# Cross-attention with a linear feed-forward: x loaded behind the third weight chunk, the reciprocal deviation applied to the query groups

### What does this kernel compute?

```python
D, H, DK = 512, 16, 32
def layernorm(x): m, v = mean(x), var(x); return (x - m) / sqrt(v + 1e-5)

def attention(Q, C, mask):                      # x: (4, 1024, 512), ctx: (4, 2048, 512)
    q, k, v = heads(Q @ W_q.T + b_q), heads(C @ W_k.T + b_k), heads(C @ W_v.T + b_v)
    s = where(mask == 0, -inf, einsum('bhqd,bhkd->bhqk', q, k) / sqrt(DK))
    return merge(softmax(s) @ v) @ W_o.T + b_o

x = x + attention(layernorm(x), ctx, mask)      # mask keeps only the padding positions
h = layernorm(x) @ weight @ aux_weight1 @ aux_weight2
out = x + tanh(h + bias)
```

### What does the change do?

x is loaded in two halves, ahead of the fourth chunk of w1 and w2 instead of ahead of the third. The constants shrink from 128 rows to 16. wv is requested only when the rows to gather are known, and w3 and the output bias behind the small row transfers. GpSimd issues two gathers ahead of w2's last low part and two behind it. The rows of x are only centred before the transpose. The reciprocal deviation is turned into a row by four matmuls of a matrix of ones with a scaled identity; VectorE multiplies each query group by that row as it leaves PSUM. The queries move to banks 4 to 7 and the context's transposes to banks 0 to 3; the four groups of the query product are split in a high and a low part and ordered anew. ScalarE rounds x's transposes ahead of most of wq, and VectorE writes the gather's row numbers between the moments of x's two halves.

```diff
--- before.py
+++ after.py
@@ -42,17 +42,16 @@
 Q_PARTS, K_PARTS = (0, 1, 0), (0, 0, 1)
 
 
-C_P, C_BEFORE, C_SLOT, C_FIRST, C_ONES, C_TILE, NCONST = 0, 1, 17, 33, 161, 289, 290
+C_BEFORE, C_SLOT, C_FIRST, C_ONES, C_TILE, NCONST = 0, 16, 32, 160, 288, 289
 
 
 def constants():
 
-    c = np.zeros((P, NCONST), np.float32)
-    c[:, C_P] = np.arange(P)
+    c = np.zeros((NT, NCONST), np.float32)
     t = np.arange(NT)
     c[:NT, C_BEFORE:C_BEFORE + NT] = t[:, None] < t[None, :]
     c[:NT, C_SLOT:C_SLOT + NT] = t[None, :]
-    c[:NT, C_FIRST:C_FIRST + P] = t[:, None] * P
+    c[:NT, C_FIRST:C_FIRST + P] = t[:, None] * P + np.arange(P)[None, :]
     c[:NT, C_ONES:C_ONES + P] = 1.0
     c[:NT, C_TILE] = t
     return c
@@ -105,6 +104,7 @@
 
         x_sb = at("x_sb", [P, QT, D], F32, r_qst)
         qst_hi, qst_lo = split("qst", [P, HG, NQ], r_qst)
+        qst_raw = at("qst_raw", [P, HG, NQ], F32, r_qst + 8 * KB)
         a_hi, a_lo = split("a", [P, HG, NQ], r_qst)
 
         w12_hi, w12_lo, w12_raw = weight("w12", r_w12)
...
@@ -132,6 +132,7 @@
 
         r_v = region(8 * KB)
         xn, vals = at("xn", [P, QT, D], F32, r_v), at("vals", [P, GT, D], F32, r_v)
+        rstd_diag, rstd_rows = at("rstd_diag", [P, QT, P], F32, r_v), at("rstd_rows", [P, NQ], F32, r_v + 2 * KB)
 
         r_bo = region(2 * KB)
         bo_b = at("bo_b", [P, D], F32, r_bo)
...
@@ -312,8 +315,10 @@
                              .rearrange("p a (b c) -> p (a b) c", c=P), mT_lo[:, :].bitcast(F32)).then_inc(m_rows, 16)
 
             for kc in range(KC):
-                if kc == 2:
-                    sp.dma_start(x_sb[:, :, :], x.rearrange("(t p) d -> p t d", p=P)).then_inc(x_in, 16)
+                if kc == KC - 1:
+                    for half in range(2):
+                        sp.dma_start(x_sb[:, 2 * half:2 * half + 2, :],
+                                     x[half * 2 * P:(half + 1) * 2 * P, :].rearrange("(t p) d -> p t d", p=P)).then_inc(x_in[half], 16)
                 sp.dma_start(w1_raw[:, kc, :], w1[:, kc, :]).then_inc(w12_in[kc], 16)
                 sp.dma_start(w2_raw[:, kc, :], w2[:, kc, :]).then_inc(w12_in[kc], 16)
                 if kc == 0:
@@ -323,16 +328,15 @@
             sp.dma_start(wq_raw[:, :, :], wq).then_inc(wq_in, 16)
             sp.dma_start(bqkv_c[:, :], bqkv).then_inc(bqkv_in, 16)
             sp.dma_start(wk_raw[:, :, :], wk).then_inc(wk_in, 16)
+            sp.wait_ge(rows_ready, 2)
             sp.dma_start(wv_raw[:, :, :], wv).then_inc(wv_in, 16)
-            sp.dma_start(bo_b[:, :], bo.partition_broadcast(P)).then_inc(bo_in, 16)
-            sp.dma_start(w3_raw[:, :, :], w3).then_inc(w3_in, 16)
-
             sp.wait_ge(ones_set, 3)
             sp.wait_ge(p12_ps, KC)
             sp.dma_start(ks[MAX_ROW:MAX_ROW + 2, :, :].bitcast(F32).rearrange("p h (a n) -> p (h a) n", n=P),
                          less_rows[:, :].unsqueeze(1).to_broadcast([2, H * GT, P])).then_inc(ks_rows, 16)
-            sp.wait_ge(rows_ready, 2)
             mask_in_rows(0)
+            sp.dma_start(w3_raw[:, :, :], w3).then_inc(w3_in, 16)
+            sp.dma_start(bo_b[:, :], bo.partition_broadcast(P)).then_inc(bo_in, 16)
             for m in range(2):
                 stack_q(m)
             sp.wait_ge(ctxT_ps, GT)
@@ -515,27 +519,55 @@
 
 
             pe.wait_ge(xT_h, QT)
-            for m in range(HG):
-                cols = slice(m * P, (m + 1) * P)
-                pe.wait_ge(p12_raw, m + 1)
-                for left, right in ((wq_hi, xT_hi), (wq_hi, xT_lo), (wq_lo, xT_hi)):
+            pe.wait_ge(wq_h, 1)
+
+            def query_high(m):
+                pe.wait_ge(xT_l, m + 1)
+                for right in (xT_hi, xT_lo):
                     if right is xT_lo and m == 0:
                         pe.wait_ge(xT_l, QT)
                     for kc in range(KC):
-                        if left is wq_lo and m == 0:
-                            pe.wait_ge(wq_l, kc + 1)
-                        ins = M.matmul(ps[:, m, :], left[:, kc, cols], right[:, kc, :], start=left is wq_hi and right is xT_hi and kc == 0,
-                                       stop=left is wq_lo and kc == KC - 1)
+                        if m == 0:
+                            pe.wait_ge(wq_h, kc + 1)
+                        M.matmul(ps[:, 4 + m, :], wq_hi[:, kc, m * P:(m + 1) * P], right[:, kc, :],
+                                 start=right is xT_hi and kc == 0, stop=False)
+
+            def query_low(m):
+                for kc in range(KC):
+                    if m == 0:
+                        pe.wait_ge(wq_l, kc + 1)
+                    ins = M.matmul(ps[:, 4 + m, :], wq_lo[:, kc, m * P:(m + 1) * P], xT_hi[:, kc, :], start=False, stop=kc == KC - 1)
                 ins.then_inc(q_ps, 1)
-                if m >= 1:
-                    for j in ((0, 1), (2, 3), ())[m - 1]:
-                        pe.wait_ge(ctx_in[j], 16)
-                        transposes(4 + j, lambda c: ctx_sb[:, j, c * P:(c + 1) * P]).then_inc(ctxT_ps, 1)
+
+            def transpose_ctx(j):
+                pe.wait_ge(p12_raw, j + 1)
+                pe.wait_ge(ctx_in[j], 16)
+                transposes(j, lambda c: ctx_sb[:, j, c * P:(c + 1) * P]).then_inc(ctxT_ps, 1)
+
+            query_high(0)
+            query_high(1)
+            pe.wait_ge(diag_ready, QT)
+            pe.wait_ge(ones_set, 3)
+            for t in range(QT):
+                ins = M.matmul(ps[:, 7, t * P:(t + 1) * P], ones[:, :].bitcast(F32), rstd_diag[:, t, :], start=True, stop=True)
+            ins.then_inc(rstd_ps, 1)
+            query_low(0)
+            query_low(1)
+            transpose_ctx(0)
+            transpose_ctx(1)
+            query_high(2)
+            query_low(2)
+            transpose_ctx(2)
+            transpose_ctx(3)
+            pe.wait_ge(rstd_done, 1)
+            query_high(3)
+            query_low(3)
 
             pe.wait_ge(wk_l, KC)
             pe.wait_ge(ctxT_l, GT)
             for m in range(HG):
                 cols = slice(m * P, (m + 1) * P)
+                pe.wait_ge(q_raw, m + 1)
                 product(4 + m, lambda kc: (wk_hi[:, kc, cols], wk_lo[:, kc, cols]),
                         lambda kc: (ctxT_hi[:, kc, :], ctxT_lo[:, kc, :])).then_inc(k_ps, 1)
             def one_pass(n):
@@ -545,8 +577,6 @@
                 if n < V_PASSES:
                     if n == 0:
                         pe.wait_ge(wv_l, KC)
-                    if n % BANK_PASSES == 0:
-                        pe.wait_ge(q_l, bank + 1)
                     left, right = ((ctxT_hi, wv_hi), (ctxT_hi, wv_lo), (ctxT_lo, wv_hi))[which]
                 else:
                     if n == V_PASSES:
@@ -677,11 +707,11 @@
 
             def high_ctx(j):
                 act.wait_ge(ctxT_ps, j + 1)
-                high(ctxT_hi[:, :, j * P:(j + 1) * P], ps[:, 4 + j, :].rearrange("p (a c) -> p a c", c=P), ctxT_h)
+                high(ctxT_hi[:, :, j * P:(j + 1) * P], ps[:, j, :].rearrange("p (a c) -> p a c", c=P), ctxT_h)
 
             def high_q(m):
-                act.wait_ge(q_ps, m + 1)
-                A.activation(qst_hi[:, m, :], ps[:, m, :], ACT.Identity, bias=bq_c[:, m:m + 1]).then_inc(q_h, 1)
+                act.wait_ge(q_raw, m + 1)
+                A.activation(qst_hi[:, m, :], qst_raw[:, m, :], ACT.Identity, bias=bq_c[:, m:m + 1]).then_inc(q_h, 1)
 
             def values(k, j):
 
...
@@ -726,34 +753,46 @@
                     act.wait_ge(p12_mean, 1)
                 A.activation(w12_hi[:, m, :], w12_raw[:, m, :], ACT.Identity, bias=minus_mean[:, m:m + 1]).then_inc(p12_h, 1)
 
-            raw_p12(0)
-            raw_p12(1)
-            for t in range(QT):
+
+            def high_xT(t):
                 act.wait_ge(xT_ps, t + 1)
                 high(xT_hi[:, :, t * P:(t + 1) * P], ps[:, 4 + t, :].rearrange("p (a c) -> p a c", c=P), xT_h)
-            raw_p12(2)
-            raw_p12(3)
+
+            def high_wv(kc):
+                act.wait_ge(wv_in, 16)
+                high(wv_hi[:, kc, :], wv_raw[:, kc, :], wv_h)
+
+            high_xT(0)
+            high_xT(1)
+            act.wait_ge(wq_in, 16)
+            high(wq_hi[:, 0, :], wq_raw[:, 0, :], wq_h)
+            high_xT(2)
+            high(wq_hi[:, 1, :], wq_raw[:, 1, :], wq_h)
+            high_xT(3)
+            for kc in range(2, KC):
+                high(wq_hi[:, kc, :], wq_raw[:, kc, :], wq_h)
+            for m in range(KC):
+                raw_p12(m)
+            act.wait_ge(rstd_ps, 1)
+            high(rstd_rows[:, :], ps[:, 7, :], rstd_done)
             act.wait_ge(wk_in, 16)
             for kc in range(KC):
                 high(wk_hi[:, kc, :], wk_raw[:, kc, :], wk_h)
             act.wait_ge(bqkv_in, 16)
             high_q(0)
-            act.wait_ge(wv_in, 16)
-            for kc in range(2):
-                high(wv_hi[:, kc, :], wv_raw[:, kc, :], wv_h)
             high_q(1)
             high_ctx(0)
             high_ctx(1)
-            for kc in range(2, KC):
```

(93 more changed lines are left out.)

### What does the profiler show before the change?

The page is one execution under the profiler, slowest core; times in us unless marked ns, Lnnn a source line. Parts: engine busy times, 40 slices in busy tenths (PEclk is TensorE's granted clock), DMA queues, the critical chain, the costliest instruction groups (busy, mean ns, idle before and its releaser), DMA issues.

```text
span 165.7 us, 2059 instructions; the slowest of 8 cores (163.4 to 165.7 us)
## 1 busy us (share of the span) xinstructions
PE 148.6 (90%) x736; PEld 98.2 (59%) x736; DVE 109.7 (66%) x214; ACT 79.1 (48%) x121; POOL 79.7 (48%) x52
## 2 busy tenths in 40 slices
PE   0669886993999999999999999999999989999991
PEld 0537665682888888878864434345433326888890
DVE  0517996143254567777797856758699896699862
ACT  3121478862655322122258968448478962211341
POOL 1002679998660000004993997969849640000081
PEclk9995999999999999999999999999999999999999
DMA  4979998999909996535025000000000002000015
GB/s 129 141 168 365 316 338 210 198 297 163 211 27 232 227 262 210 211 67 191 0 32 229 0 0 0 4 4 0 0 4 2 2 4 67 8 2 0 0 63 190
DMA packets 8976, 18.95 MB, mean 114 GB/s; under 512 B 1394, under 2 KB 2306, under 8 KB 8322
## 3 DMA queue, kind: packets, MB, share of 16 engines
q1 hardware_dynamic: 8642, 17.73, 40.4%
q0 software_dynamic: 320, 1.05, 2.1%
HBM read 11.24 MB, written 1.05 MB: 74 GB/s over the span
## 4 chain that ended last, share of the span: by engine, by line
PE 63%; DMA 15%; POOL 5%; SPq 5%; issue 5%; DVE 3%; ACT 2%; POOLq 0%
PE ps L559 13%; PE ps L410 10%; DMA ctx_sb<-in_ctx,rows_i 10%; PE ps L393 7%; PE ps L395 7%; PE ps L394 7%; PE ps L439 7%; PE ps L429 5%; DMA w_raw<-in_w 5%; PE ps L447 4%; DVE m_run L973 3%; POOL sums L858 3%; SPq L318 3%; POOL ctx_sb L834 2%; SPq L317 2%
## 5 line engine op out<-in xcount | busy, mean ns | idle before, releaser
L973 DVE TENSOR_REDUCE m_run<-ps 128x1 f32<-128x512 f32 x64 | 44.0, 692 | 16.9 <-PE ps L410 16.3
L698 ACT ACTIVATE prob<-ps 128x1024 f32<-128x1024 f32 x32 | 31.3, 1023 | 12.4 <-PE ps L429 12.0
L858 POOL TENSOR_TENSOR sums<-prob 128x2048 f32<-128x2048 f32 x7 | 32.1, 4589 | 10.4 <-ACT prob L698 10.4
L410 PE MATMUL ps<-ks,qs 97*128 97x512 f32 x64 | 26.7, 420 | 0.4 <-DVE m_run L973 0.4
L429 PE MATMUL ps<-qs,ks 99*128 99x512 f32 x64 | 20.3, 411 | 0.0
L410 PEld LDWEIGHTS ps<-ks,qs 97*128 97x128 f32 x64 | 11.9, 187 | 13.7 <-DVE m_run L973 10.1
L841 POOL TENSOR_TENSOR wf_lo<-wf_raw,wf_hi 128x512 fp32r<-128x512 f32 x4 | 5.1, 1291 | 28.4 <-ACT wf_hi L670 28.4
L439 PE MATMUL ps<-prob,vals 128*32 128x512 f32 x128 | 17.0, 604 | 0.0
L899 POOL TENSOR_TENSOR y_out<-y_out,x 128x512 f32<-128x512 f32 x3 | 3.9, 1295 | 23.9 <-ACT y_out L817 23.9
L429 PEld LDWEIGHTS ps<-qs,ks 99*128 99x128 f32 x64 | 11.3, 189 | 6.6 <-ACT prob L698 3.2
L471 PE MATMUL ps<-w_hi 128*128 128x512 f32 x16 | 6.1, 520 | 7.5 <-ACT w_hi L670 7.5
(11 more groups left out here) (135 smaller groups left out, 325.6 us busy)
## 6 DMA issues: line engine op xcount, KB each, us to landing
w_raw<-in_w SPq DMA_DIRECT2D x8, 256.0 KB, 8.0
x_sb<-in_x SPq DMA_DIRECT2D x1, 1024.0 KB, 11.2
wq_raw<-in_wq SPq DMA_DIRECT2D x1, 1024.0 KB, 10.3
wk_raw<-in_wk SPq DMA_DIRECT2D x1, 1024.0 KB
wv_raw<-in_wv SPq DMA_DIRECT2D x1, 1024.0 KB
w_raw<-in_w SPq DMA_DIRECT2D x1, 1024.0 KB, 27.5
qs<-qst_hi SPq DMA_DIRECT2D x4, 256.0 KB, 8.0
ks<-kst_hi SPq DMA_DIRECT2D x4, 256.0 KB, 3.8
```

Source lines behind the costliest of these rows:

```text
L410: M.matmul(ps[:, 4 + turn % 2, :], qs[0:MASK_ROW + 1, h, qt * P:(qt + 1) * P], ks[0:MASK_ROW + 1, h, :], start=True, stop=True).then_inc(n ...
L698: A.activation(prob[:, u % 4, 2 * half:2 * half + 2, :], ps[:, 2 * half:2 * half + 2, :], ACT.Exp, scale=SCALE).then_inc(exp_done, 1)
L858: G.tensor_tensor(sums[:, pair % 2, :, :], prob[:, u % 4, :, :], prob[:, u % 4 + 1, :, :], ALU.add).then_inc(sum_done, 1)
L973: V.tensor_reduce(dst, ps[:, 4 + turn % 2, :], AX, ALU.max).then_inc(nat_done, 1)
```

### What were the times without the change?

| | before |
|---|---|
| median of 3 runs | 166.78 us (166.33 to 168.35) |
| the profiled execution's own time | 167.57 us |
| its span, slowest core | 165.7 us |
| spans of all cores | 163.4 to 165.7 us |
| granted TensorE clock of the cores | 0.979 to 1.0 |
| PE busy | 148.6 us, 90% of the span |
| DVE, ACT, POOL busy | 109.7, 79.1, 79.7 us |
| transferred | 18.95 MB |

### What happened to the run time?

Change in run time: +5.8%.

The changed kernel takes 176.16 us (median of 4 runs, 175.18 to 177.34) where the kernel before takes 167.56 us (median of 4 runs, 166.33 to 170.02; three of them are those of the table of before). The ratio is 1.058, 95% interval 1.045 to 1.071: slower by almost 6%. Ratios here compare only runs in which no die of the chip was slowed at a lower clock, so a ratio need not be the quotient of two medians.

A forecast was written before the change was run, and what follows sets the result against it. Bound by a chain of transfers and TensorE for the first 44 us, TensorE almost never idle after; 2.4 us before the key product plus 0.6 us before the query product gave 3.0 us, 166.8 to 163.8 us, range 161.5 to 166.6.

The forecast's parts named there:

- Four VectorE multiplies that are not on TensorE's chain.: Query groups, before the key product: four added VectorE multiplies, counted as small work that does not delay TensorE.
- The deviation no longer stands ahead of the centred rows.: Before the query product: 2 us of small steps no longer precede the centred rows, but two other operations do.
- The clock: Ahead of 27.3 us: earlier feeding brings TensorE to its fast pace earlier, giving back up to 2 us.
- The context: Between first query matmul and key product: earlier gathers remove TensorE's waits for the gathered context, 2.6 us.
- the sum's 2.4: Gain between first query matmul (27.3 us) and key product (44.3 us): 3.4 us idle, less about 1 us added work.
- The added work: Four added 128-column matmuls, about 1 us, plus four VectorE multiplies held to be off TensorE's chain.
- Ahead of the query product: Before 27.3 us: perhaps 1 us held at the fourth chunk, up to 2 us back from faster pace; 0.6 us gained.
- The way to the other side: w2's and w1's last low parts 2 us later, key product at 45 us or more, about 168 us; over 2% slower: 0.05.

### Why was the prediction wrong?

The prediction said 163.8 us, a gain of 3.0 us; the kernel takes 176.16 us, 5.8% more than before. The main cause is contention between VectorE and GpSimd: the change put VectorE operations that read both tensors from SBUF on TensorE's chain, at the time when GpSimd makes the weights' low parts. They were held up until a running GpSimd operation ended: steps of 0.16 us took up to 1.28 us. TensorE waited for VectorE twice, 3.1 and 2.4 us, and ran 5.3 and 3.0 us at half clock behind those waits. Half of the slow stretches is lost time, so the two stalls come to about 9.7 us (an estimate), where the medians differ by 8.6. With GpSimd started only behind the last low part of x's transpose, and the scaled queries written back to PSUM, all the change's work still there and both stalls gone, the kernel took 167.12 us, 1.010 times the kernel before (interval 0.999 to 1.021): the loss is gone to within the measurement.

Point by point:

- "Four VectorE multiplies that are not on TensorE's chain." This step failed. The multiplies themselves took 0.68 us each, but they left the queries in SBUF, and the rounding behind them then took 1.33, 1.33 and 1.6 us beside GpSimd where it had taken 0.75 with the query in PSUM. In VectorE's program the context's low parts, which the key product needs, stand behind these roundings. TensorE waited 2.4 us. Writing the multiplied queries back to PSUM and rounding them from there, with nothing else changed, brought the time from 176.16 to 172.73 us (ratio to the kernel before 1.035 instead of 1.058) and that wait to 0.2 us.
- "The deviation no longer stands ahead of the centred rows." True, but the prediction did not ask where its steps went: between the low parts of x's transpose, the last of which TensorE needs for its first query group. Counted at the 0.16 us that such a step takes alone they cost little; on the slowest core four of the nine took 1.28, 0.68, 1.19 and 1.19 us behind the low part of wq that GpSimd was making, and the last low part of x was ready at 33.7 us. With GpSimd held back and every step left in place they took 0.15 to 0.16 us, and the time fell from 176.16 to 172.05 us (ratio 1.026).
- The clock. The prediction counted on a clock that rises earlier and had no term for one that falls. Behind the first wait TensorE ran 5.3 us at a granted clock of 0.50, for work that would take half of that, 2.65 us, at full clock (an estimate from the ratio of the two clocks); behind the second it lost 1.5 us of 3.0 in the same way. The price of a wait is the wait and the slow stretch behind it; the sum had only room for the wait.
- The context. Forecast: the waits for it, 2.6 us, go, against about 1 us for four added matmuls. That makes 1.6 us; the sum's 2.4 is all 3.4 us of TensorE's idle time less the 1 us, so it also counted 0.7 us of wait for the low part of wq, for which it named no reason. Both kinds of wait went, the second by luck. The 2.6 us are those of the slowest core; the mean of the cores was 1.4. With x normalised in full ahead of its transpose again and the rest of the change in place, the stretch from the first query matmul to the first key matmul took 13.2 us on every core, where it had taken 15.3 in the mean.
- The added work. With both stalls removed this stretch took 15.5 us, so applying the deviation to the queries costs 2.3 us of it, not 1. The four matmuls take about 1 us, as forecast. TensorE waits another 0.6 to 0.8 us for the scaled identities that they read, which VectorE makes beside GpSimd.
- Ahead of the query product. Forecast: 0.6 us gained, from a wait of 1 us at the fourth chunk against a clock that rises earlier. Measured: the wait for w2's last low part is there, 1.9 us on the slowest core and 1.0 us in the mean; TensorE's matmuls come 0.23 us apart from 15.6 us on the slowest core, where on the slowest core of the kernel before they came 0.43 us apart until 17.5 us; and the query product starts 1.2 us earlier in the mean of the cores, 26.8 us against 28.0. The sign was right. This gain hangs on the deviation being out of the way: with x normalised in full ahead of the transposes again the query product starts at 31.1 us, and that version took 168.09 us, the same as before (ratio 1.003, 0.998 to 1.008).
- The way to the other side that the prediction named, late low parts of w2 and w1, was not the one that happened. Making w2's last low part ahead of the gathers again gave 175.62 us, 0.5 us of the 8.6 by which the medians differ. On one core the wait for it, 1.3 us, went, and TensorE's wait for VectorE grew from 3.1 to 4.7 us: a single small step stood there for 5.33 us, through all four of GpSimd's operations on wq.

The Trainium skill states the rule in SBUF — State Buffer, section Who interferes with whom: a VectorE instruction with two SBUF inputs contends with a GpSimd instruction that reads SBUF, whoever is first holds the shared ports for its whole length, and an instruction with at most one SBUF input, outside the modes that use both read ports for one tensor, is not held up. This case's traces agree on what contends: 0.16 us against 1.28 us for a step on four values per partition, 0.75 us with a PSUM operand against 1.33 to 1.6 us without one for the rounding. On how long it lasts they go further: where w2's last low part came first, a step that began during GpSimd's last gather was not let through between the operations that followed, and stood for 5.33 us until all four were done.

Behind 3.1 us of standing still TensorE's granted clock was 0.50, 1.2 of 2.4 GHz. The Trainium skill has this in TensorE: Matmul & The Clock Gate, section HAM oscillation — how this bites in real kernels, where waits between groups of matmuls put the array back to half rate and the work after them starts slow. The trace agrees: behind the wait the matmuls come 0.43 us apart instead of 0.23.

What stays open: whether the 1% between the kernel with both stalls removed and the kernel before is real (its interval reaches down to 0.999; the mean spans of the cores, 164.1 against 162.8 us, point the same way); why one step moved on with each GpSimd operation in the changed kernel, and one stood through all four where w2's low part came first; and how the kernel with both stalls removed would do with the four scaled identities out of GpSimd's way, which took 4.04 us there instead of 0.86. That wasn't tried.

### What carries over to other kernels?

When work moves to VectorE, look at what GpSimd does in the same microseconds and where both operands lie: an operation priced at 0.16 us from a quiet stretch can cost a whole GpSimd operation, here 1.26 us, or several in a row, once 5.33 us, when both of its tensors are in SBUF. Keeping one operand in PSUM, even by writing a result back there, frees it, and cost nothing here: the multiply took 0.69 us into PSUM and 0.68 into SBUF. The bank is then taken until its last reader is done. A wait that is short but stops TensorE altogether is to be priced with the half-clock stretch behind it, here 2.65 us for a wait of 3.1. Not every wait has one behind it: with both stalls removed, TensorE still waited 1.3 us ahead of the query product's first matmul and 0.6 us for the identities, and its granted clock stayed at 1.00 from 28 to 44 us.

### What did the runs show of the hardware?

- A held-up operation's length is set by GpSimd, not by its own size: a step on 128x4 values, issued at 27.33 us just behind the start of a GpSimd operation of 1.26 us, ended after 1.28 us. Two such steps in a row were each caught by the next GpSimd operation (1.19 us each). With w2's last low part made ahead of the gathers, one step stood for 5.26 to 5.62 us on seven of the eight cores, through all four GpSimd operations.
- GpSimd is slowed too: the four operations on wk took 5.96 us beside the roundings from SBUF and 5.05 us beside those from PSUM.
- Operations with a single tensor input are caught as well: the four scaled identities (128x128, a per-partition scalar) took 4.04 us beside GpSimd and 0.86 us without it. The centring of x (four operations on 128x512, a per-partition scalar) took 2.72 to 3.29 us in the changed kernel, beside GpSimd's last low part of w2, and 1.67 or 1.68 us where the deviation came first and GpSimd had finished that low part.
- The fall of the clock can come late. After the wait of 2.4 us TensorE ran from 51.8 to about 53.2 us with its matmuls 0.23 us apart, then 3.0 us at a granted clock of 0.50.
